# Second attention without a prepare stage: weights built during routing, tokens turned two at a time

### What does this kernel compute?

```python
x = x + 0.5 * soft_moe(layernorm(x))
x = x + attention_1(layernorm(x))          # 16 heads of 64, ALiBi, causal
x = x + 0.5 * soft_moe(layernorm(x))
x = x + 0.5 * top2_moe(layernorm(x))       # one routing decision per sequence
x = x + attention_2(layernorm(x))
x = x + 0.5 * top2_moe(layernorm(x))

def attention_2(x):
    kv = (x @ w_kv_down) @ w_kv_up
    k, v = kv[..., :HD], kv[..., HD:]
    q = x @ w_q
    att = softmax(causal(q_h @ k_h.T * 64 ** -0.5))
    return (att @ v_h) @ w_out

def top2_moe(x):
    probs = softmax(x.mean(axis=1) @ gate_w)
    top_w, top_i = top_k(probs, 2); top_w /= top_w.sum()
    return sum over k of top_w[k] * (gelu(x @ w1[top_i[k]] + b1) @ w2[top_i[k]] + b2)
```

### What was edited?

`prepare` goes. `Attention` for the second attention is made before the first top-2 block and handed to it. `route` loads kv_down, kv_up and w_q, TensorE turns kv_down ahead of the tokens and multiplies it into kv_up behind the logits, GpSimd scales w_q, ScalarE copies the hi parts and a full copy of kv; `chosen_experts` makes the lo parts on GpSimd behind the first pair's w1 split. `attend` normalises the tokens of all eight sequences itself: sequence 0 ahead of the slots, 1 in slot (-1, 7), and two each in slots (0, 0), (0, 1) and (0, 2). The first attention uses the same code, so its sequences 4 and 5 move to slot (-1, 7) and 6 and 7 to slot (0, 0); its phase before (`combine_and_prepare`) is reordered. The first four value matmul groups read the token pair itself and not the copy made by DMA.

```diff
-    if not att.alibi:
-        prepare(core, att.pre, att.w, xt_hi, xt_lo, att.w_split)
-        core.end_phase()
-    attend(core, att, xt_hi, xt_lo, rest=range(HALF, B) if att.alibi else ())
+    attend(core, att, core.pair_hi, core.pair_lo, range(HALF if att.alibi else 0, B))
     core.end_phase()
-def prepare(core, pre, w, xt_hi, xt_lo, w_split):
...
+        xn = sb("xn", [P, 2, TT, D])
+        def rest_at(b, k):
+            if not isinstance(b, int) or b != 0 or 2 + 2 * k >= len(rest):
+                return ()
+            return (2 + 2 * k, 3 + 2 * k)
...
+                sp.dma_start(rel[:], att.w["rel"]).then_inc(s_rel, 16)
+                if rest[0] == 0:
+                    sp.wait_ge(s_xl, 1)
                 for j in range(TT):
                     tokens(0, j)
-                sp.dma_start(rel[:], att.w["rel"]).then_inc(s_rel, 16)
...
-                    pe.wait_ge(s_xt[j], 32 * (seq(b, k + 2) + 1))
                     cols, tile = slice(T * half, T * half + T), slice(P * j, P * j + P)
-                    pe.matmul(zs[1][:], xt_seq[:, 0, tile], w_split[:, 2, 0, cols], start=True, stop=False)
-                    pe.matmul(zs[1][:], xt_seq[:, 1, tile], w_split[:, 2, 0, cols], start=False, stop=False)
-                    pe.matmul(zs[1][:], xt_seq[:, 0, tile], w_split[:, 2, 1, cols], start=False,
-                              stop=True).then_inc(s_v, 1)
+                    if isinstance(n, int) and n < 2:
+                        hi, lo = xt_hi[:, 0, tile], xt_lo[:, 0, tile]
+                    else:
+                        pe.wait_ge(s_xt[j], 32 * (seq(b, k + 2) + 1))
+                        hi, lo = xt_seq[:, 0, tile], xt_seq[:, 1, tile]
+                    pe.matmul(zs[1][:], hi, w_split[:, 2, 0, cols], start=True, stop=False)
+                    pe.matmul(zs[1][:], lo, w_split[:, 2, 0, cols], start=False, stop=False)
+                    pe.matmul(zs[1][:], hi, w_split[:, 2, 1, cols], start=False, stop=True).then_inc(s_v, 1)
...
-                    if rest and isinstance(b, int) and b == 0 and k == 0:
-                        for j in range(HALF):
+                    if isinstance(b, int) and b == -1 and k == PAIRS - 1:
+                        for j in range(1 if rest[0] == 0 else 0, 2):
                             turn_rest(j)
+                    for j in rest_at(b, k):
+                        turn_rest(j)
+                if rest[0] == 0:
+                    turn_rest(0)
+                    pe.wait_ge(s_xl, 1)
...
+                norm_root(core, act, st, rest_tiles, s_var, s_root, 1)
+                if rest[0] == 0:
+                    rest_high(0)
...
+                    if isinstance(b, int) and b == -1 and k == PAIRS - 1:
+                        for j in range(1 if rest[0] == 0 else 0, 2):
                             rest_high(j)
+                    for j in rest_at(b, k):
+                        rest_high(j)
...
+                    if j >= 2:
+                        dve.wait_ge(s_turned, j - 1)
                     for t in range(TT):
-                        tile = TT * (HALF + j) + t
-                        ins = nc.vector.tensor_scalar(xn[:, j, t], x[:, tile], st["mean"][:, tile:tile + 1],
+                        tile = TT * rest[j] + t
+                        ins = nc.vector.tensor_scalar(xn[:, j % 2, t], x[:, tile], st["mean"][:, tile:tile + 1],
...
-                if rest:
-                    norm_chain(core, dve, Links(dve, s_chain), st, rest_tiles, s_var, s_root, 1)
-                    for j in range(HALF):
-                        normed(j)
+                    nc.vector.tensor_tensor(xt_lo[:, rest[j]], (turn0, turn1)[j % 2][:],
+                                            xt_hi[:, rest[j]].bitcast(F32), ALU.subtract).then_inc(s_xl, 1)
+                norm_chain(core, dve, Links(dve, s_chain), st, rest_tiles, s_var, s_root, 1)
+                normed(0)
+                normed(1)
+                if rest[0] == 0:
+                    rest_low(0)
                 dve.wait_ge(s_rel, 16)
                 def slot(b, k, work):
                     if "S" in work:
                         for o in range(8):
                             shift(b, k, o)
+                    for j in rest_at(b, k):
+                        normed(j)
...
-                    if rest and isinstance(b, int) and b == 0 and k == 0:
-                        for j in range(HALF):
+                    if isinstance(b, int) and b == -1 and k == PAIRS - 1:
+                        for j in range(1 if rest[0] == 0 else 0, 2):
                             rest_low(j)
+                    for j in rest_at(b, k):
+                        rest_low(j)
...
                     ins.then_inc(s_mix, 1)
-                    if b == B - 2:
+                    if b == HALF + 1:
                         turn_tokens(0)
                         turn_tokens(1)
-                for b in range(2, HALF):
-                    turn_tokens(b)
+                    if b == HALF + 2:
+                        turn_tokens(2)
+                        turn_tokens(3)
...
-                for b in range(HALF + 1):
+                for b in range(HALF):
                     add(b)
-                    if b > 0:
-                        stats(b - 1)
+                    stats(b)
                 dve.wait_ge(s_stat, TT * HALF)
                 norm_chain(core, dve, Links(dve, s_chain), st, first_tiles, s_var, s_root, 1)
+                add(HALF)
                 normed(0)
                 normed(1)
+                stats(HALF)
                 add(HALF + 1)
-                stats(HALF)
                 normed(2)
-                add(HALF + 2)
+                normed(3)
                 stats(HALF + 1)
-                normed(3)
                 xt_low(0)
                 xt_low(1)
-                add(HALF + 3)
+                add(HALF + 2)
                 stats(HALF + 2)
-                stats(HALF + 3)
                 xt_low(2)
                 xt_low(3)
+                add(HALF + 3)
+                stats(HALF + 3)
...
                 sp.dma_start(b2_rows[:], w["b2"]).then_inc(s_in, 16)
+                if att is not None:
+                    sp.dma_start(wkd[:], att.w["kv_down"]).then_inc(s_kv_in, 16)
+                    sp.dma_start(wk, att.qk[1]).then_inc(s_kv_in, 16)
+                    sp.dma_start(wv[:], att.w["kv_up"][:, H * DH:2 * H * DH]).then_inc(s_kv_in, 16)
+                    sp.dma_start(wq, att.qk[0]).then_inc(s_q_in, 16)
                 sp.wait_ge(s_ix, 1)
                 sp.dma_start(choice[0:1, :].rearrange("o (b k) -> o b k", b=B), index[:]).then_inc(s_ch, 16)
                 sp.wait_ge(s_ch, 16)
+            @block.gpsimd
+            def _(pool):
+                if att is not None:
+                    pool.wait_ge(s_q_in, 16)
+                    pool.sem_inc(s_seen, 1)
+                    nc.gpsimd.tensor_scalar(wq, wq, DH ** -0.5, None, ALU.mult).then_inc(s_qs, 1)
             @block.vector
...
             @block.scalar
             def _(act):
                 norm_root(core, act, st, ALL, s_var, s_root, 1)
+                if att is not None:
+                    act.wait_ge(s_kd, 1)
+                    nc.scalar.copy(wkd_t[:], bank[7][:, 0:P]).then_inc(s_kdt, 1)
                 for b in range(B):
                     act.wait_ge(s_t, b + 1)
                     nc.scalar.copy(xt_hi[:, b], bank[b % U][:]).then_inc(s_hi, 1)
...
                 nc.scalar.activation(prob[:], logit[:], ACT.Exp, bias=neg[:, 0:1], scale=1.0,
                                      accum_out=total[:, 0:1]).then_inc(s_exp, 1)
+                if att is not None:
+                    for c in range(4):
+                        cols = slice(T * (c % 2), T * (c % 2) + T)
+                        act.wait_ge(s_kv, c + 1)
+                        nc.scalar.copy(att.w_split[:, 1 + c // 2, 0, cols], kv_bank[c][:]).then_inc(s_wh, 1)
+                        nc.scalar.copy(att.kv[:, c // 2, cols], kv_bank[c][:]).then_inc(s_full, 1)
+                    act.wait_ge(s_qs, 1)
+                    nc.scalar.copy(att.w_split[:, 0, 0], wq).then_inc(s_wh, 1)
             @block.tensor
             def _(pe):
+                if att is not None:
+                    pe.wait_ge(s_kv_in, 48)
+                    pe.transpose(bank[7][:, 0:P], wkd[:], ident[:]).then_inc(s_kd, 1)
                 for b in range(B):
...
                 pe.transpose(bank[4][:, 0:E_MOE * HB], b1_rows[:], ident[0:E_MOE * HB, 0:E_MOE * HB])
                 pe.transpose(bank[4][:, E_MOE * HB:E_MOE * (HB + 1)], b2_rows[:],
                              ident[0:E_MOE, 0:E_MOE]).then_inc(s_bt, 1)
+                if att is not None:
+                    pe.wait_ge(s_kdt, 1)
+                    for c in range(4):
+                        if c > 0:
+                            pe.wait_ge(s_lo, U + c)
+                        up = (wk, wv[:])[c // 2]
```

(128 more changed lines are left out.)

### What did one profiled run look like?

How to read it: one execution, slowest core, us unless ns; L and a number is a source line. 1 busy time by engine, 2 the same in 40 slices (tenths; PEclk the granted TensorE clock), 3 DMA queues, 4 the chain that set the end, 5 groups by cost and what they waited for, 6 DMA issues and landing times. The chain is left out here.

```text
span 2087.1 us, 44852 instructions
## 1 busy us (share of the span) xinstructions
PE 1897.5 (91%) x13339; PEld 1481.9 (71%) x13339; DVE 1741.9 (83%) x5158; ACT 1445.6 (69%) x3799; POOL 140.8 (7%) x128
## 2 busy tenths in 40 slices
PE   5989789999999999969897795899999999999599
PEld 4877667777777777748777673677777777777377
DVE  6867789999999999958775695899999999899687
ACT  3547378778777778745472683777787777787477
POOL 0013300000000000000030330000000000000043
PEclk9999999999999999989998897999999999999799
DMA  2002000000000000000020421000000000000032
GB/s 67 1 11 81 29 9 7 8 8 3 11 8 3 11 6 5 1 21 1 1 61 1 121 62 37 12 4 8 8 5 9 8 3 11 6 5 1 9 113 83
DMA packets 69108, 44.72 MB, mean 21 GB/s; under 512 B 9448, under 2 KB 61792, under 8 KB 68960
## 3 DMA queue, kind: packets, MB, share of 16 engines
q1 hardware_dynamic: 68960, 43.17, 7.2%
HBM read 32.58 MB, written 2.10 MB: 17 GB/s over the span
## 5 line engine op out<-in xcount | busy, mean ns | idle before, releaser
L536 ACT ACTIVATE a_prob<-a_prob,a_neg_max 128x512 f32<-128x512 f32 (+3 forms) x1024 | 571.2, 561 | 248.0 <-DVE a_neg_max L609 248.0
L609 DVE CUSTOM_DVE_ANT_0 a_prob<-bank,a_rel 128x512 f32<-128x512 f32 (+3 forms) x1024 | 431.5, 486 | 16.6 <-issue 11.9
L465 PE MATMUL bank<-ident,a_prob 128*128 128x128 f32 x2560 | 373.7, 277 | 15.6 <-DVE a_prob L638 8.0
L465 PEld LDWEIGHTS bank<-ident,a_prob 128*128 128x128 f32 x2560 | 289.9, 141 | 105.1 <-ACT a_pt L541 44.3
L638 DVE TENSOR_SCALAR a_prob<-a_prob,a_inv 128x512 f32<-128x512 f32 (+3 forms) x1024 | 314.9, 382 | 4.5
L482 PE MATMUL bank<-a_pt,a_v 128*64 128x512 f32 (+3 forms) x2048 | 303.9, 439 | 0.0
L482 PEld LDWEIGHTS bank<-a_pt,a_v 128*64 128x64 f32 x2048 | 135.9, 136 | 152.7 <-issue 119.1
L541 ACT COPY a_pt<-bank 128x512 f32<-128x512 f32 x384 | 218.6, 570 | 4.0 <-PE bank L465 4.0
L536 ACT ACTIVATION_READ_ACCUMULATOR a_prob<-a_prob,a_neg_max 128x1 f32 x1024 | 197.9, 193 | 0.0
L428 PE MATMUL bank<-a_k_pair,a_q_pair 64*128 64x128 f32 (+3 forms) x1024 | 180.9, 347 | 16.6 <-DVE a_k_pair L625 10.1
L616 DVE COPY a_pt<-bank 128x512 f32<-128x512 f32 x256 | 175.2, 684 | 6.2 <-PE bank L465 5.8
(11 more groups left out here) (298 smaller groups left out, 3699.6 us busy)
## 6 DMA issues: line engine op xcount, KB each, us to landing
t_w<-in_L_ffn_w SPq DMA_DIRECT2D x64, 256.0 KB, 3.9
early<-in_L_ffn_w SPq DMA_DIRECT2D x32, 256.0 KB, 2.9
a_xt_seq<-pair_hi SPq DMA_DIRECT2D x64, 64.0 KB, 1.8
a_xt_seq<-pair_lo SPq DMA_DIRECT2D x64, 64.0 KB, 1.9
x_tokens<-in_L_attn_x SPq DMA_DIRECT2D x4, 512.0 KB, 7.3
out<-x_tokens SPq DMA_DIRECT2D x8, 256.0 KB, 2.4
early<-in_L_attn_w_qkv SPq DMA_DIRECT2D x2, 512.0 KB, 4.5
a_wo<-in_L_attn_w_out SPq DMA_DIRECT2D x2, 512.0 KB, 4.5
```

The costliest lines, as they stand in the source:

```text
L465: ins = pe.transpose(turn_to[c][:, col:col + P], prob[:, ring, u, src:src + P], ident[:])
L536: nc.scalar.activation(tile, tile, ACT.Exp, bias=neg_max[:, ring, o:o + 1], scale=-1.0, accum_out=total[:, ring, o:o + 1]).then_inc(s_e, 1)
L609: nc.vector.tensor_tensor_reduce(out=prob[:, ring, u, at:at + size], in0=score_at(u, i), in1=rel[:, T - size:T], scale=-slope, scalar=-MAS ...
```

### What were the times without the change?

| | |
|---|---|
| median of 3 runs | 2089.97 us (2088.56 to 2093.12) |
| the profiled execution | 2088.88 us, span 2087.1 us |
| PE busy | 1897.5 us (91%) |
| VectorE (DVE) busy | 1741.9 us (83%) |
| ScalarE (ACT) busy | 1445.6 us (69%) |
| GpSimd (POOL) busy | 140.8 us (7%) |
| mean granted TensorE clock | 0.963 of full speed |

### What was predicted before the run?

Nothing was taken as saturated: the second attention waits on a serial chain. Gains and costs of 23.5 - 8 - 1.5 - 7 + 4.5 make 11.5 us faster, 2078.5 us, 8 times in 10 between 2069 and 2087.

### Faster or slower?

The kernel now needs 0.79% less time.

The median fell from 2090.34 us (5 runs, 2088.56 to 2094.47) to 2074.7 us (5 runs, 2072.3 to 2077.71): a ratio of 0.9921, 95% interval 0.9909 to 0.9932. The profiled execution's span went from 2087.1 to 2072.9 us, 14.2 us less.

What follows compares the result with a forecast made beforehand.

Steps and rivals of the forecast that it cites:

- The head of the second attention: Last statistics to the second attention's first score matmul: 38.0 us become 14.5 us, a gain of 23.5 us.
- The routing: Routing: TensorE waits some 3 us for two weight loads; kv matmuls and ScalarE copies add about 5; together 8 us.
- The experts: Expert phase: GpSimd's three remainders, about 7 us, come before the second expert pair's split and cost 1.5 us.
- The second attention's slots that take the tokens of sequences 2 to 7: First three attention slots: preparing six sequences' tokens costs about 7 us in all, partly within VectorE's waits for ScalarE.
- The first attention: First attention and phase before: token turns move forward and first matmul waits for no copy, about 4.5 us gained.

### Why was the prediction right, and where its terms were off?

The main cause: the second attention waited for a serial chain over all eight sequences and the weights, and now it waits for one sequence. From the last statistics to the first score matmul passed 37.98 us before and 13.53 us after. This gain of 24.45 us is partly given back, 7.21 us in the routing, 2.97 us in the experts and 4.58 us in the second attention's first slots; the first attention adds 4.28 us to the gain. Both halves of the change pay: with the tokens put back into a phase of their own the kernel took 2080.28 us, with the weights put back 2079.09 us, and with neither put back 2074.7 us.

- **The head of the second attention (forecast: 38.0 us become 14.5).** Right, 13.53 us. Barrier, normalising chain, one sequence normalised, turned and split came out nearly as summed from the trace before; the stretch from the first value matmul to the first score took 5.56 us where 6.75 was carried over, mostly because VectorE's first subtraction had waited there for the mask's load, which is now issued first (read from the traces, not run alone).
- **The routing (forecast: 8 us longer, 3 us of waiting for weights ahead of the tokens and 5 us of kv matmuls and copies at the end).** Right in both terms, 7.21 us. TensorE stood 3.15 us longer before its first token, waiting for two weight loads. With kv_down turned behind the tokens the routing took 28.53 us instead of 31.93, which shows the first term, 3.40 us; the remaining 3.81 us, 1.2 us less than forecast, are the kv matmuls and the copies at the end.
- **The experts (forecast: 1.5 us, because GpSimd's three remainders delay the split of the second expert pair's first weights, w1).** The size was 2.97 us and the mechanism was wrong. TensorE did not wait for the split. It waited for the lo parts of the hidden layer (`t_hid_lo`), which VectorE makes by subtraction, and these subtractions ran at a third of their speed while GpSimd worked. In the kernel after, VectorE, then GpSimd, then TensorE:

```profile
1169.17 7.81 DVE L1811 TENSOR_TENSOR t_hid_lo<-t_hid,t_hid_hi 128x512 fp32r<-128x512 f32 x4 [6.01 <-ACT t_hid_hi L1755]
```

```profile
1166.16 2.39 POOL L1674 TENSOR_TENSOR a_w_split<-early,a_w_split 128x1024 fp32r<-128x1024 f32 x1
1168.52 5.21 POOL L1674 TENSOR_TENSOR a_w_split<-a_kv,a_w_split 128x1024 fp32r<-128x1024 f32 x2
```

```profile
1174.33 0.50 PE L1707 MATMUL bank<-t_hid_lo,t_w_hi 128*128 128x512 f32 x1 [0.95 <-DVE t_hid_lo L1811]
...
1177.04 0.51 PE L1707 MATMUL bank<-t_hid_lo,t_w_hi 128*128 128x512 f32 x1 [0.72 <-DVE t_hid_lo L1811]
...
1177.49 0.49 PE L1689 MATMUL bank<-pair_hi,t_w_hi 128*128 x1
```

  The last line is TensorE's first matmul with the second pair's w1, and it shows no wait for GpSimd. The delay of the split that was forecast was there, but a longer one covered it: GpSimd had this split ready 18.44 us into the phase, TensorE came to it after 19.49 us, and in the kernel before after 16.83 us; by an estimate from these times the split alone would have cost 1.6 us. All the phase's subtractions for `t_hid_lo`, with their shortest, median and longest time in ns:

```profile
L1811 DVE TENSOR_TENSOR t_hid_lo<-t_hid,t_hid_hi x64: 677/685/2880, 1169.2 to 1261.2; 128x512 fp32r<-128x512 f32 x64
```

  The first four took 7.81 us, 1.95 us each, where the median is 0.685 us. With GpSimd's three remainders moved to the end of the phase the start recovered in full (first output addition 31.01 us into the phase, as before) and the loss reappeared at the end, where the sixth output addition came 5.57 us later than in the kernel before.

  The Trainium skill, page "SBUF — State Buffer", section "Who interferes with whom", says that a VectorE instruction with two SBUF inputs contends with a GpSimd instruction that reads SBUF. The trace agrees: the subtractions that took 1.95 us in place of 0.685 read two SBUF tiles, and GpSimd's remainders beside them read SBUF too.
- **The second attention's slots that take the tokens of sequences 2 to 7 (forecast: 7 us).** 4.58 us, from the first score to the first output addition. Each of three slots got some 3.4 us of VectorE work (2.14 us of normalising, 1.28 us of subtraction), and each grew only by about 1.5 us on average (4.58 / 3): VectorE's waits for ScalarE in these slots took up the rest. This term was mis-sized: the forecast let only a third of the work vanish in those waits, and more than half did. With the tokens in a phase of their own the stretch was back to 36.86 us, against 36.33 before and 40.91 after.
- **The first attention (forecast: 4.5 us won, from token turns moved forward in the phase before it and a first matmul without the copy).** The size was right, 4.28 us at the routing's start, but only one of its two reasons. Moving the turns forward won 0.1 us: the next phase's first VectorE instruction is at 243.10 us against 243.21. TensorE waits 1.03 and 2.12 us for VectorE between the mixings instead of 1.88 us behind them, and VectorE's second pair of normalisations took 3.15 us beside GpSimd's bias additions, where a pair of the same size in the attention took 2.14 us. The rest, 4.4 us, came inside the attention, whose first output addition moved from 293.70 to 289.16 us. Of it 2.8 us came up to the first score, as forecast: the first value matmul had come 2.56 us behind VectorE's first instruction, waiting for the copy, and now starts with it. Before, then after:

```profile
245.77 0.80 PE L407 MATMUL bank<-a_w_split,a_xt_seq 128*128 128x512 f32 x1 [6.43 <-DMA a_xt_seq<-pair_lo]
```

```profile
243.10 0.47 PE L317 MATMUL bank<-a_w_split,pair_hi 128*128 128x512 f32 x1 [2.94 <-PEq L81]
```

  The other 1.6 us came in the first slots, where four sequences in one slot became two each in two slots; the forecast had no term for that. This part was read from the traces and not run alone, and five kernels with the same code up to the routing began it up to 2.4 us apart, so 4.28 us is known to a microsecond or so.

The forecast gain of 11.5 us, to 2078.5 us, was too cautious by some 4 us of the median: the slots cost 2.4 us less than forecast, the head and the routing were better by another 1.7 us together, and the experts took 1.5 us back. The profiled span fell by 14.2 us, the median by 15.6. That the sum came within 4 us is partly luck: the experts' term named a wait that did not decide and had half the size, the turns moved forward in the first attention's preparation won almost nothing, and errors the other way covered both.

### What carries over to other kernels?

A stage between two barriers that runs engines in turns over every item costs its whole length; ask how many items the next stage needs to begin, do only those ahead of it, and put the others where the engines already wait (here 3.4 us of VectorE work in a slot made it about 1.5 us longer). Weights that need no token belong into an earlier phase with idle time, but behind the work that this phase is waited for: made ready ahead of the tokens they cost 3.40 us that another order of the same instructions did not. And work given to GpSimd is not free because GpSimd idles: look at what VectorE does in the same microseconds.

### What was not expected of the hardware?

GpSimd instructions with two operands in SBUF stretched VectorE's to several times their length, some tiny ones too. Beside three subtractions of 128x1024 on GpSimd, put at the end of the expert phase, a VectorE instruction of one element per partition, 0.22 us otherwise, took 2.08 us, though the one just ahead of it, also of one element per partition, kept its 0.20 us; a 128x512 split took 2.81 us instead of 0.75. With the three at the start of the phase the longest 128x512 subtraction took 2.88 us instead of 0.685. The cost of some 8 us of GpSimd work depended on where it fell: 2.97 us of the phase at its start (3.38 and 3.53 us in two other kernels with the same order there), 5.91 us (111.29 - 105.38) at its end.
